# Attention of a two-layer block: queries and keys projected transposed, mask added by TensorE, maximum and norm folded into the exponential

## The edit

Four sequences form a group. q and k are projected transposed (features on partitions, 512 tokens of a group on the columns), in blocks of 128 features, into a ring of three PSUM banks that also serves v, the norms and the output projection. VectorE multiplies each block by a cosine and a sine table, four transfers per block exchange the two halves of each head between partitions, and GpSimd adds. The norms come from squares summed by a selector product on TensorE, then logarithm, exponential and one Newton step; k is multiplied by its norm, q's norm becomes the scale of the exponential. The mask goes into the score bank by a bfloat16 product; VectorE takes only the maximum, the exponential gets it as a bias and also returns its sums, GpSimd divides the probabilities, and the output product gives the transposed result directly. Scores use three PSUM banks. Some constants and weights are released after the recurrence. The feed-forward is unchanged.

```diff
+        rot[:, 2 * i] = np.concatenate([cos * s] * 4, 1).T
+        rot[:, 2 * i + 1] = np.concatenate([sin * s, -sin * s] * 2, 1).T
...
+        sel[head == j, 32 + j] = 1.0
+        sel[head == j, 2 + j] = 1.0
+        sel[p % 32 == 2 + j, 64 + DH * j:64 + DH * j + DH] = 1024.0
...
+        hh, hl = kit.sb("hh", [D, 2, 4, N], F32R), kit.sb("hl", [D, 2, 4, N], F32R)
+        qT, kT = kit.sb("qT", [128, 2, 4, 512]), kit.sb("kT", [128, 2, 4, 512])
+        vt = kit.sb("vt", [N, 2, 4, INNER])
...
+        ring = [kit.ps(f"ring{i}", [128, 512]) for i in range(RING)]
+        p_s = [kit.ps(f"p_s{i}", [128, 512]) for i in range(3)]
+        p_t, p_o = kit.ps("p_t", [128, 512]), kit.ps("p_o", [128, 512])
...
+            def swap(w, g, c):
+                n = block_number(w, g, c)
+                sp.wait_ge(s_u, n + 1)
+                if n >= 3:
+                    sp.wait_ge(s_add, n - 2)
+                for lo, hi in ((0, 32), (32, 0), (64, 96), (96, 64)):
+                    sp.dma_start(t2[lo:lo + 32, n % 3, :], ut[hi:hi + 32, n % 3, :]).then_inc(s_swap[n % 3], 16)
...
+            def add(w, g, c):
...
+                n = block_number(w, g, c)
+                to = (kT if w == "k" else qT)[:, g % 2, c, :]
+                pool.wait_ge(s_rel, item[w, g, c] + 1)
+                pool.wait_ge(s_swap[n % 3], 64 * (n // 3 + 1))
+                pool.tensor_tensor(to, to, t2[:, n % 3, :], ALU.add).then_inc(s_add, 1)
...
+            def divide(b, j):
...
+                pool.wait_ge(s_rinv, half(b, j) + 1)
+                pool.tensor_tensor(pr[:, j, :, :], pr[:, j, :, :],
+                                   rinv[:, b % 2, j, :, None].to_broadcast([N, 4, N]), ALU.mult).then_inc(s_P, 1)
...
+            def claim(i):
+                if i >= RING:
+                    pe.wait_ge(s_rel, i - RING + 1)
+                return bank(i)
...
+            def project(w, g, c):
...
+                to = claim(item[w, g, c])
+                q = 128 * c + (INNER if w == "k" else 0)
+                high, low = hh[:, g % 2, :, :].rearrange("p b n -> p (b n)"), hl[:, g % 2, :, :].rearrange("p b n -> p (b n)")
+                pe.wait_ge(s_hh, g + 1)
+                pe.matmul(to[:, :], w_high[:, q:q + 128], high, start=True, stop=False)
+                pe.matmul(to[:, :], w_low[:, q:q + 128], high, start=False, stop=False)
+                pe.wait_ge(s_hl, g + 1)
+                pe.matmul(to[:, :], w_high[:, q:q + 128], low, start=False, stop=True).then_inc(s_fill, 1)
...
+            def square_sums(g):
...
+                to = claim(item["ss", g])
+                for i, w in enumerate(("k", "q")):
+                    pe.wait_ge(s_sq, block_number(w, g, 3) + 1)
                     for c in range(4):
...
+                        m = pe.matmul(to[32 * c:32 * c + 32, :], sel[:, 32 * i:32 * i + 32], sq[:, 4 * i + c, :],
+                                      start=(i == 0), stop=(i == 1), skip_group_check=True)
+                m.then_inc(s_fill, 1)
...
+            def q_norms(g):
...
+                to = claim(item["rq", g])
+                pe.wait_ge(s_r, g + 1)
+                for u in range(4):
+                    t = pe.transpose(to[:, 128 * u:128 * u + 128], rr[:, 128 * u:128 * u + 128], ident)
+                t.then_inc(s_fill, 1)
...
+            def k_norms(g, c):
...
+                to = claim(item["rk", g, c])
+                rows = slice(32 * c, 32 * c + 32)
+                pe.matmul(to[:, :], sel[rows, 64:192], rr[rows, :], start=True, stop=True).then_inc(s_fill, 1)
...
+            def scores(b):
...
+                if b >= 1:
+                    pe.wait_ge(s_exp, half(b, 1) - 2)
+                pe.wait_ge(s_rel, item["rk", g, 3] + 1)
+                pe.wait_ge(s_add, block_number("q", g, 3) + 1)
+                to = [p_s[half(b, j) % 3] for j in range(2)]
+                for j in range(2):
+                    pe.matmul(to[j][:, :], r.ident_h[:, :], r.mask4[:, :], start=True, stop=False, skip_group_check=True)
                 for c in range(4):
...
+                    for j in range(2):
+                        rows, toks = slice(64 * j, 64 * j + 64), slice(128 * u, 128 * u + 128)
+                        m = pe.matmul(to[j][:, 128 * c:128 * c + 128], qT[rows, g % 2, c, toks], kT[rows, g % 2, c, toks],
+                                      start=False, stop=True, skip_group_check=True)
+                m.then_inc(s_S, 1)
...
+            def output(b):
...
+                for c in range(4):
+                    for j in range(2):
+                        h = 2 * c + j
+                        m = pe.matmul(p_o[64 * j:64 * j + 64, 128 * c:128 * c + 128], vt[:, g % 2, u, DH * h:DH * h + DH],
+                                      prT[:, j, c, :], start=True, stop=True, skip_group_check=True)
+                m.then_inc(s_O, 1)
...
+            for s in range(-AFRONT, B + 3):
+                g, u = divmod(s, 4)
+                transpose_p(s - 1, 1)
+                if u == 3:
+                    out_project(s)
+                    project("k", g + 2, 0)
+                    scores(s + 1)
+                    project("k", g + 2, 1)
+                    output(s - 1)
+                    project("k", g + 2, 2)
+                    transpose_p(s, 0)
+                    project_v(g + 1, 1)
...
+            def square(w, g, c):
...
+                act.activation(sq[:, block_number(w, 0, c), :], bank(i)[:, :], ACT.Square).then_inc(s_sq, 1)
...
+            def first_norms(g):
...
+                act.wait_ge(s_rel, item["ss", g] + 1)
+                act.activation(lns[:, :], ssc[:, :], ACT.Ln, scale=float(2 ** 20)).then_inc(s_ln, 1)
+                act.wait_ge(s_ln, g + 1)
+                if g >= 1:
+                    act.wait_ge(s_r, g)
+                act.activation(r0[:, :], lns[:, :], ACT.Exp, scale=-0.5).then_inc(s_r0, 1)
+                act.wait_ge(s_r0, g + 1)
+                act.activation(r0s[:, :], r0[:, :], ACT.Square).then_inc(s_r0s, 1)
...
+            def exps(b, j):
...
+                act.wait_ge(s_bias, b + 1)
+                if b >= 1:
+                    act.wait_ge(s_T, half(b - 1, j) + 1)
+                for c in range(4):
+                    e = act.activation(pr[:, j, c, :], p_s[half(b, j) % 3][:, 128 * c:128 * c + 128], ACT.Exp,
+                                       scale=sc8[:, g % 2, u, j, c:c + 1], bias=bias[:, b % 2, j, c:c + 1],
+                                       accum_out=sums[:, b % 2, j, c:c + 1])
...
+            def rotate(w, g, c):
...
+                i, n = item[w, g, c], block_number(w, g, c)
+                dve.wait_ge(s_sq, n + 1)
+                if g >= 2:
+                    dve.wait_ge(s_S, 4 * (g - 1))
+                if n >= 3:
+                    dve.wait_ge(s_swap[n % 3], 64 * (n // 3))
+                t = 2 if w == "k" else 0
+                src = bank(i)[:, :].rearrange("p (b n) -> p b n", b=4)
+                to = (kT if w == "k" else qT)[:, g % 2, c, :].rearrange("p (b n) -> p b n", b=4)
+                dve.tensor_tensor(ut[:, n % 3, :].rearrange("p (b n) -> p b n", b=4), src,
+                                  tab[:, t + 1, None, :].to_broadcast([128, 4, N]), ALU.mult).then_inc(s_u, 1)
+                dve.tensor_tensor(to, src, tab[:, t, None, :].to_broadcast([128, 4, N]), ALU.mult).then_inc(s_rel, 1)
+            def keep_v(g, u):
...
+                dve.tensor_copy(vt[:, g % 2, u, :], bank(i)[:, :]).then_inc(s_rel, 1)
...
+            def floor(g):
...
+                dve.tensor_scalar(ssc[:, :], bank(i)[:, :], 1e-24, None, ALU.max).then_inc(s_rel, 1)
...
+            def newton(g):
...
+                dve.scalar_tensor_tensor(out=nw[:, :], in0=ssc[:, :], scalar=-float(2 ** 19), in1=r0s[:, :],
+                                         op0=ALU.mult, op1=ALU.mult).then_inc(s_w, 1)
+                dve.wait_ge(s_w, g + 1)
+                dve.scalar_tensor_tensor(out=rr[:, :], in0=nw[:, :], scalar=1.5, in1=r0[:, :],
+                                         op0=ALU.add, op1=ALU.mult).then_inc(s_r, 1)
...
+            def scale_k(g, c):
...
+                dve.wait_ge(s_add, block_number("k", g, c) + 1)
+                dve.tensor_tensor(kT[:, g % 2, c, :], kT[:, g % 2, c, :], bank(i)[:, :], ALU.mult).then_inc(s_rel, 1)
...
+            def maxima(b):
...
+                for j in range(2):
+                    m = dve.tensor_reduce(nm[:, b % 2, j, :], p_s[half(b, j) % 3][:, :].rearrange("p (c n) -> p c n", c=4),
+                                          X, ALU.max, negate=True)
+                m.then_inc(s_nm, 1)
+                dve.wait_ge(s_nm, b + 1)
+                dve.wait_ge(s_rel, item["rq", g] + 1)
+                dve.tensor_tensor(bias[:, b % 2, :, :], nm[:, b % 2, :, :], sc8[:, g % 2, u, :, :], ALU.mult).then_inc(s_bias, 1)
...
+            for s in range(-AFRONT, B + 3):
+                g, u = divmod(s, 4)
+                if u == 3:
+                    residual(s)
```

(286 more changed lines are left out.)

419 lines of the change are left out of this document (105 added, 314 removed).

## The computation

```python
# per layer, 8 heads of 64, the 4096 tokens in sequences of 128
q, k, v = split(shift_token(x) @ wqkv)            # 128 -> 3 x 512
q = l2norm(q) * qs;  k = l2norm(k) * ksc          # per head
q = q * cos * scale + rotate_half(q) * sin * scale
k = k * cos / scale + rotate_half(k) * sin / scale
sim = (8 * q) @ k.T
sim = where((i < j) | (i > j + 64), -big, sim)
x = x + (softmax(sim) @ v) @ wo
```

## Baseline

| quantity | value |
|---|---|
| median time of 3 runs | 1398.29 us (1394.68 to 1402.15) |
| span of the profiled execution | 1398.2 us |
| busy PE, DVE, ACT, POOL | 1057.3, 981.5, 634.4, 889.2 us |

### Its profile

The page is one execution under the profiler, slowest core; times in us unless marked ns, Lnnn a source line. Parts: engine busy times, 40 slices in busy tenths (PEclk is TensorE's granted clock), DMA queues, the critical chain, the costliest instruction groups (busy, mean ns, idle before and its releaser), DMA issues. The chain is left out here.

```text
span 1398.2 us, 20977 instructions
## 1 busy us (share of the span) xinstructions
PE 1057.3 (76%) x5553; PEld 804.5 (58%) x5553; DVE 981.5 (70%) x2969; ACT 634.4 (45%) x1105; POOL 889.2 (64%) x602
## 2 busy tenths in 40 slices
PE   7222209995566658999999987997899999987897
PEld 4000008995455547777777763555777777774554
DVE  6777406775444458999989972666999989993565
ACT  2222103442222227766766752325776767663332
POOL 1777763444777749899898960007988888990000
PEclk9555558997555559999999997998999999998899
DMA  9931117873222200000000000000000000000001
GB/s 269 267 105 50 52 46 197 247 247 114 53 51 53 53 16 1 1 0 0 0 0 0 0 1 0 0 0 1 1 1 0 0 0 0 0 1 0 8 23 30
DMA packets 82607, 66.08 MB, mean 47 GB/s; under 512 B 21394, under 2 KB 69756, under 8 KB 82556
## 3 DMA queue, kind: packets, MB, share of 16 engines
q1 hardware_dynamic: 74220, 48.49, 12.3%
q0 software_dynamic: 8192, 16.76, 4.4%
q10 hardware_dynamic: 144, 0.25, 0.1%
HBM read 33.84 MB, written 31.65 MB: 47 GB/s over the span
## 5 line engine op out<-in xcount | busy, mean ns | idle before, releaser
L957 POOL TENSOR_TENSOR at_rn<-at_ss,at_minus_half 128x16 f32<-128x16 f32 x64 | 242.3, 3786 | 57.2 <-DVE at_ss L1203 54.7
L288 POOL DMA_INDIRECT xbuf<-ds_x1tok,ds_dest x128 | 129.4, 1011 | 74.3 <-issue 40.3
L773 POOL DMA_INDIRECT rc_rows<-obuf,r_ix x128 | 123.9, 968 | 48.3 <-issue 38.7
L966 POOL TENSOR_TENSOR at_qn<-at_t 128x1024 f32<-128x1024 f32 x62 | 148.5, 2396 | 0.0
L1025 PE MATMUL at_p_s<-at_kT,at_qT 128*128 128x256 f32 x512 | 136.8, 390 | 7.6 <-ACT at_kT L1135 4.2
L970 POOL TENSOR_TENSOR at_qn<-at_qn,at_rn 128x1024 f32<-128x1024 f32 x62 | 135.9, 2193 | 8.9
L1042 PEld LDWEIGHTS at_p_o<-at_vaug,at_prT 128*128 128x128 f32 x1024 | 129.4, 192 | 14.0 <-ACT at_prT L1146 9.2
L1141 ACT ACTIVATE at_pr<-at_sm 128x512 f32<-128x512 f32 x128 | 80.7, 630 | 124.0 <-DVE at_sm L1239 123.0
L1042 PE MATMUL at_p_o<-at_vaug,at_prT 128*128 128x65 f32 x1024 | 129.9, 270 | 7.4 <-ACT at_prT L1146 4.1
L1232 DVE CUSTOM_DVE_ANT_0 at_sm<-at_p_s,r_mask 128x128 f32<-128x128 f32 x512 | 117.3, 283 | 22.6 <-issue 22.4
L1377 POOL TENSOR_TENSOR ff_rs<-ff_vs,ff_minus_half 128x4 f32<-128x4 f32 x16 | 16.1, 1008 | 147.2 <-DVE ff_vs L1496 147.2
(11 more groups left out here) (218 smaller groups left out, 2690.6 us busy)
## 6 DMA issues: line engine op xcount, KB each, us to landing
xbuf<-ds_zero SPq DMA_DIRECT2D x5, 2048.0 KB, 17.3
ex_xe<-xbuf SPq DMA_DIRECT2D x32, 320.0 KB, 3.2
obuf<-ex_oe SPq DMA_DIRECT2D x32, 320.0 KB, 2.3
ex_we<-in_L_ffn_w SPq DMA_DIRECT2D x96, 64.0 KB, 2.6
ds_xtok<-in_x SPq DMA_DIRECT2D x4, 512.0 KB, 6.3
xbuf<-ds_x1tok,ds_dest POOLq DMA_INDIRECT x128
r_xc<-in_x SPq DMA_DIRECT2D x4, 512.0 KB
rc_rows<-obuf,r_ix POOLq DMA_INDIRECT x128, 2.5
```

What stands on the lines that cost most here:

```text
L288: pool.indirect_dma_start(xbuf, bass.IndirectOffsetOnAxis(ap=dest[:, b, k:k + 1], axis=0), x1tok[:, b, :], None, bounds_check=SLOTS - 1, o ...
L773: pool.indirect_dma_start(rows[:, u, k, :], None, obuf, bass.IndirectOffsetOnAxis(ap=r.ix[:, c, k:k + 1], axis=0)).then_inc(s_g[u], 16)
L957: pool.tensor_tensor(rn[:, u, :], ss[:, u, :], minus_half[:, :], ALU.pow).then_inc(s_rn, 1)
L966: pool.tensor_tensor(qn[:, u, :], t1[:, u, :], t2[:, u, :], ALU.add).then_inc(s_add, 1)
```

## On the chip

The edit cost 3.0% of the run time.

The changed kernel takes 1442.22 us (1435.39 to 1458.49, 4 runs) against 1399.6 us beside it: ratio 1.0295, 95% interval 1.0256 to 1.0335, so it is 3% slower. One of the four runs, at 1458.49 us, is more than 1.5% above the fastest; it counts in the median and not in the ratio.

The account below looks back on a forecast made before the run. TensorE was taken as the bound: 8.7 us per sequence and about 38 us at the ends gave 316 us per attention, 29 less, twice: 1398 - 58 = 1340 us. The range was 1265 to 1425 us in 8 of 10 cases.

Parts of the forecast that it names:

- What the engines have to do: Attention, busy time per sequence: GpSimd about 5 us, VectorE about 7, ScalarE 7 to 7.6.
- TensorE's stream: Attention, TensorE's products per sequence: 10.9 us without overlap, 7.7 with full overlap; partial overlap expected, TensorE as the bound.
- The way to the slower side that I named: Attention: small products do not overlap, TensorE needs 10.9 us per sequence, near 1450 us; slower by over 0.5%: chance 0.22.
- the allowance for gaps: Attention: fixed engine order, three-bank ring and transfers before GpSimd's adds put gaps on top, giving 8.7 us per sequence.
- a period of 8.7 us per sequence: Attention: predicted time per sequence with TensorE as the bound and gaps included, against 9.41 us before.
- the chain only at the start of a phase: Start of each attention: group 0 must pass the norm chain before any score, within about 38 us at the ends.
- transfers stand ahead of GpSimd's adds: Attention: the exchange puts a transfer of some microseconds ahead of each GpSimd add, so gaps come on top.
- the forecast's 38 us at the ends of a phase: Ends of each attention: about 38 us beyond the periods, since group 0 must pass the norm chain before any score.

## Looking back

### Why the prediction was wrong

The forecast was 1340 us, faster; measured were 1442.22 us, slower. The main cause is that TensorE, the engine that the work falls to once GpSimd is relieved, stands in its fixed order of work waiting for two chains that run through the other engines (the norms, and the divided probabilities), and behind many of these stands works at the lower clock. With both chains cut and the exchange of half-heads left out (constant norms, no division, no transfers), and TensorE's own instructions all kept, the kernel took 1302.2 us, 140 us less.

- **What the engines have to do was sized right.** Per sequence GpSimd was forecast at about 5 us, VectorE at 7, ScalarE at 7 to 7.6; busy were 4.9, 6.5 and 7.0. GpSimd, busy 9.07 of 9.41 us before, is no longer the bound.
- **TensorE's stream was bounded right, at its low side.** I gave 7.7 us per sequence if products on separate parts of the array overlap fully and 10.9 if not at all. They overlap: eight score products take 1.16 us instead of 1.84, eight selector sums 1.92 instead of 7.4. The Trainium skill, page "TensorEngine Tiling (Array Packing)", section "Theoretical Speedup", gives up to 2 times for a dimension of at most 64 and up to 4 times for at most 32; the trace agrees, with about 1.6 and 3.8. Without its waits the stream came to 32.6 us per group of four sequences, 8.15 per sequence. The way to the slower side that I named, products that do not overlap, with 1450 us, did not happen: the time came out near it for another reason.
- **The step that failed is the allowance for gaps.** I said that fixed orders, the ring and the transfers put gaps on top of TensorE's stream, and took a period of 8.7 us per sequence, without working the gaps out from any chain. From the third to the eighth group the period was 44.1 us per group in the first attention (580.03 to 800.38, five groups) and 42.0 in the second (1042.02 to 1251.98), 11.0 and 10.5 per sequence. The 2.3 and 1.8 us that are missing, over 24 of the 32 sequences of each attention, make about 99 us, and the forecast was 102 us off. The rest of the attentions, 107 and 108 us, is what the forecast had for the other eight sequences and the ends (8 times 8.7 and 38, so 108).
- **The first gap is the norm chain.** Once per group, sums, floor, logarithm, exponential, square and the Newton step pass from TensorE to VectorE, ScalarE and back. The instructions add up to about 6 us, but each engine comes to its step behind other work, and it takes 10.6; 2 us of that TensorE stands. I had seen the chain only at the start of a phase. With constant norms, so without the wait, the kernel took 1379.0 us; with the same instructions merely in an earlier place on ScalarE and VectorE, 1399.0; the changed kernel took 1442.2.
- **The second is the clock.** Behind 12 of the 16 stands for the norms TensorE is granted 1.2 instead of 2.4 GHz, and the output projection takes up to 3.7 us instead of 1.9: groups take 45.7 us at a mean clock of 0.84 and 40.7 at 0.96. With eight superfluous products in the place of the wait the kernel took 1406.1 us, 36 us less with more work. The forecast had no term for this.
- **The third is the exchange of half-heads, in front of the divisions.** I had written that transfers stand ahead of GpSimd's adds; I had not seen that the divisions stand behind these adds. A reciprocal was ready at 1132.93, the add ahead of its division waited for a transfer until 1134.14, and TensorE's transposes got the result at 1136.46 after standing 2.75 us. Over five groups TensorE waited 22.1 us for divisions, and 13.8 without the transfers, so the exchange is a part of this wait and the division's own place in the chain the rest. Without the division the kernel took 1398.5 us, without the transfers 1381.9. Of the gain of the latter about 22 us belong to the starts of the two attentions (10.7 and 11.0 us), for which the forecast's 38 us at the ends of a phase had left room.
- **Where the forecast would have been right.** With the three waits out (constant norms, no transfers, no division), a group takes 34.6 us, 8.65 us per sequence, the forecast period. That kernel is 38 us faster than the forecast because of the ends of the attentions: these last 296 and 294 us, 24 times 8.65 and 89 and 86 more, where the forecast had 108. That the period meets 8.7 so closely is partly luck, since the allowance was not worked out.

What stays open: how the loss divides between the three, since each run that removes one also restores some clock; and what decides behind which stand the clock falls: in the changed kernel it fell behind a stand of 2.75 us for a division, with constant norms it stayed full behind stands of 2.15 and 2.87. The single gains of 63, 60 and 44 us sum to 167 and together give 140.

### What to carry to other kernels

Taking the load off the busiest engine moves the bound to the next, and if that one is fed by chains through three others in fixed order, its idle time has to be worked out from the chains, not from busy sums: for each wait, list what stands ahead of the producer on every engine on the way. A quick step that ends a chain (a division, a reciprocal) should not stand behind one that waits for a transfer. Short stands of TensorE cost more than they last when the clock falls behind them: filling one stand per group with needless products gave 36 us here. Moving the same instructions earlier on the other engines gave 43 us.

### What the runs showed of the hardware

- In the changed kernel, of 14 stands of 2.0 to 2.3 us on TensorE before the norms (all but those in the first group of each attention), 10 were followed by several us at 1.2 GHz and four were not: 0.66 us for four transposes became up to 1.09, 1.89 us for the output projection 3.71 (3.49 in the kernel without division). With eight products put into the stand the clock stayed full in all 14.
- An exponential of 128x128 that also returns its sums costs 463 ns and a read of the accumulator 212 ns, which overlap: the exponentials start 0.43 us apart (1134.02, 1134.45, 1134.89 in the changed kernel), against 0.6 us for one plain activation of 128x512.
- The transfers of 64 KB between partitions land a median of 2.0 us after issue, four for each block; without them the first group was 10.7 us shorter in the first attention and 11.0 in the second.
